# Eight-head edge attention: look-ups moved among the sums, two-step batches, 12 of 64 steps drawn by products, 14 unread products ahead of each chunk's sums

### What does this kernel compute?

```python
def _gat_conv(x, W, att_src, att_dst, bias, src, dst, heads, out_ch, concat):
    n = x.shape[0]
    h = (x @ W).reshape(n, heads, out_ch)
    a_src = jnp.einsum('nhc,hc->nh', h, att_src)
    a_dst = jnp.einsum('nhc,hc->nh', h, att_dst)
    logits = jax.nn.leaky_relu(a_src[src] + a_dst[dst], NEG_SLOPE)
    m = jax.ops.segment_max(logits, dst, num_segments=n)
    e = jnp.exp(logits - m[dst])
    denom = jax.ops.segment_sum(e, dst, num_segments=n)
    alpha = e / denom[dst]
    msgs = h[src] * alpha[:, :, None]
    out = jax.ops.segment_sum(msgs, dst, num_segments=n)
    out = out.reshape(n, heads * out_ch) if concat else out.mean(axis=1)
    return out + bias
...
h = x @ W_map + b_map
h = _gat_conv(h, W1, att_src1, att_dst1, b1, src, dst, heads=8, out_ch=8, concat=True)
h = jax.nn.elu(h)
out = _gat_conv(h, W2, att_src2, att_dst2, b2, src, dst, heads=1, out_ch=OUT_CH, concat=False)
```

### Which lines change?

The look-ups that ran in front of chunks 1 to 5 now run within the second half of the sums of the chunk before, one group every three steps or so, in one PSUM bank; VectorE compares and adds between its selections. Batches of drawn steps hold two steps instead of four, alternate between two PSUM banks (one batch fills one bank, where before one batch filled both), and have four buffers of sources and 24 narrower selections in a ring. Of a chunk's 64 steps 12 are drawn by products instead of 8 (10 of the last chunk's 56; 4 of the first as before), so GpSimd gathers 52. Fillers within the sums (`keep_busy`, results unread) remain in the last chunk alone, and 14 such products of 256 columns are issued behind the last transposes of each chunk's chain, ahead of its sums. Two register loads move ahead of a wait.

```diff
-DRAWN = (4, 8, 8, 8, 8, 8, 8)
+DRAWN = (4, 12, 12, 12, 12, 12, 10)
-RING = 12
+RING = 24
+SG = 2
+SRING = 4
+BEHIND = 12
+WARM = 14
...
-        product = lambda g: ps[:, 5 + g % 3, 0:EG * 3 * HEADS]
-        batches = [(c, s) for c in range(end + 1) for s in range(by_pool[c], size[c], EG)]
+        batches = [(c, s) for c in range(end + 1) for s in range(by_pool[c], size[c], SG)]
+        product = lambda g: ps[:, 5 + g % 3 if g < due[0] else 5, 0:EG * 3 * HEADS]
+        def pull_step(c, j):
+            total = NT * len(of_chunk[c + 1])
+            return 4 + j * (size[c] - 6) // max(total, size[c] - 6)
+
+        def look_step(c, i):
+            return size[c] // 2 + 2 + i * (size[c] - size[c] // 2 - 3) // (due[c + 1] - due[c])
...
-                sources(0)
-                for c in range(end + 1):
-                    places(due[c - 1] if c else 0, due[c])
-                    sources(c + 1)
+                sources(of_chunk[0])
+                places(0, due[0])
+                for c in range(end):
+                    soon = min(due[c + 1], due[c] + PRING)
+                    sources(of_chunk[c + 1][0:SRING])
+                    places(due[c], soon)
+                    sources(of_chunk[c + 1][SRING:])
+                    places(soon, due[c + 1])
...
+                    of = ps[:, 6 + m % 2, 0:SG * 3 * ROWS].rearrange("p (s n w) -> p s w n", n=3, w=ROWS)
+                    e.tensor_reduce(row(c)[:, s:s + SG, 0:ROWS], of, AX.X, ALU.add).then_inc(drawn, 1)
+
+                def beside_sums(c):
+
+                    ahead, looks = of_chunk[c + 1], due[c + 1] - due[c]
+                    total = NT * len(ahead)
+                    adds = [next(j for j in range(total) if pull_step(c, j) >= look_step(c, i)) + BEHIND for i in range(looks)]
+                    for j in range(total):
+                        find(ahead[j // NT], j % NT)
+                        if j >= NT and j % NT == BEHIND:
+                            draw(ahead[j // NT - 1])
+                        if j == RING:
+                            for i in range(min(HRING_T, looks)):
+                                compare(due[c] + i)
+                        for i in range(adds.count(j)):
+                            g = due[c] + adds.index(j) + i
+                            add(g)
+                            if g + HRING_T < due[c + 1]:
+                                compare(g + HRING_T)
+                    for i in range(looks):
+                        if adds[i] >= total:
+                            add(due[c] + i)
+                            if due[c] + i + HRING_T < due[c + 1]:
+                                compare(due[c] + i + HRING_T)
+                    draw(ahead[-1])
...
-                    ahead = of_chunk[c + 1]
-                    if ahead:
-                        find([(ahead[0], 0, NT)])
-                    for m, then in zip(ahead, ahead[1:]):
-                        find([(then, 0, RING)])
-                        draw(m)
-                        find([(then, RING, NT)])
-                    if ahead:
-                        draw(ahead[-1])
+                    if c < end:
+                        beside_sums(c)
...
+                    if g >= due[0]:
+                        e.wait_ge(added, g)
+                    elif g >= 3:
                         e.wait_ge(added, g - 2)
...
+                def pull(m, t):
+
+                    bank = ps[:, 6 + m % 2, 0:SG * 3 * ROWS]
+                    if t == 0:
+                        if m >= 2:
+                            e.wait_ge(drawn, m - 1)
+                        e.matmul(bank, zero[:, 0:P], zero[:, 0:SG * 3 * ROWS], start=True, stop=False, skip_group_check=True)
+                    e.wait_ge(ones, m * NT + t + 1)
+                    for s in range(SG):
+                        mm = e.matmul(bank[:, s * 3 * ROWS:(s + 1) * 3 * ROWS], one[:, (m * NT + t) % RING, s * P:(s + 1) * P],
+                                      parts[:, t].rearrange("p n w -> p (n w)"), start=False, stop=t == NT - 1,
+                                      skip_group_check=True)
+                    mm.then_inc(pulled, 1)
...
+                    ahead, looks = of_chunk[c + 1], due[min(c + 1, end)] - due[c]
+                    pulls_at = [pull_step(c, j) for j in range(NT * len(ahead))]
+                    looks_at = [look_step(c, i) for i in range(looks)]
+                    assert all(s < size[c] - 1 for s in pulls_at + looks_at)
+                    e.load(out_regs, out_r[0:1, first_step[c]:first_step[c] + 4])
+                    to = [e.snap(r, min_val=0, max_val=4 * 512) for r in out_regs]
                     if c:
                         e.load(first_regs, out_r[0:1, first_step[c]:first_step[c] + 1])
                         to_first = e.snap(first_regs[0], min_val=0, max_val=4 * 512)
+                    e.wait_ge(marks, 3 * c + 2)
+                    e.wait_ge(filled, c + 1)
...
-                        pulls = pulls_at.get(s, [])
-                        pull(pulls)
-                        if not pulls and half <= s < size[c] - 1:
-                            self.keep_busy(e, ps[:, 5, :], 1)
-
-                def look_ups(c):
+                        for j, at in enumerate(pulls_at):
+                            if at == s:
+                                pull(ahead[j // NT], j % NT)
+                        if s == half and looks:
+                            of = offsets(due[c], 1, 0)
+                        if s in looks_at:
+                            i = looks_at.index(s)
+                            if i + 1 < looks:
+                                then = offsets(due[c] + i + 1, 1, (i + 1) % 2)
+                            look_up(due[c] + i, of)
+                            of = then
+                        if c == end and half <= s < size[c] - 1:
+                            self.keep_busy(e, ps[:, 6, :], 1)
...
                 for c in range(end + 1):
-                    look_ups(c)
+                    if c == 0:
+                        look_ups()
                     line_up(c)
...
                     peaks_of(c)
                     if c == 0:
                         clear()
+                    self.keep_busy(e, ps[:, 6, :], WARM)
                     sums(c)
```

More of the change, by code:

```diff
@@ L1632, in edge_chunks @@
         parts = self.sb("edge_parts", [P, NT, 3, ROWS], BF16, st)
-        src_wide = self.sb("edge_src_wide", [P, 2, EG * P], F16, st)
-        one = self.sb("edge_one", [P, RING, EG * P], F16, st)
+        src_wide = self.sb("edge_src_wide", [P, SRING, SG * P], F16, st)
+        one = self.sb("edge_one", [P, RING, SG * P], F16, st)
         cut = self.sb("edge_cut", [P, 2, KJ, tiles, P], BF16, st)
@@ L1657, in edge_chunks @@
         place_in = [nc.alloc_semaphore(f"edge_place_in{b}") for b in range(PRING)]
-        src_in = [nc.alloc_semaphore(f"edge_src_in{b}") for b in range(2)]
+        src_in = [nc.alloc_semaphore(f"edge_src_in{b}") for b in range(SRING)]
         flat = ps[:].rearrange("p b n -> p (b n)")
@@ L1696, in _, with sources @@
             def _(e):
[L1697 to L1703, removed]
+                def sources(batch):
+                    for m in batch:
+                        c, s = batches[m]
+                        if m >= SRING:
+                            e.wait_ge(ones, (m - SRING + 1) * NT)
+                        at = (first_step[c] + s) * P
+                        e.dma_start(src_wide[:, m % SRING, :], self.src_scratch[at:at + SG * P].partition_broadcast(P)).then_inc(
+                            src_in[m % SRING], 16)
                 def places(lo, hi):
@@ L1744, in add, with find @@
                     e.tensor_reduce(on_dst[:, g * EG:(g + 1) * EG, :], of, AX.X, ALU.add).then_inc(added, 1)
[L1746 to L1756, removed]
+                def find(m, t):
+                    n = m * NT + t
+                    if t == 0:
+                        e.wait_ge(src_in[m % SRING], 16 * (m // SRING) + 16)
+                    if n >= RING:
+                        e.wait_ge(pulled, n - RING + 1)
+                    e.tensor_scalar(one[:, n % RING, :], src_wide[:, m % SRING, :], self.tile_ids[:, t:t + 1], None,
+                                    ALU.is_equal).then_inc(ones, 1)
                 def draw(m):
@@ L1830, in _ @@
                 for m in of_chunk[0]:
-                    find([(m, 0, NT)])
+                    for t in range(NT):
+                        find(m, t)
                     draw(m)
@@ L1837, in _ @@
                     n = size[c]
[L1838 to L1844, removed]
+                    if c == 0:
+                        for g in range(due[0]):
+                            compare(g)
+                            if g >= 2:
+                                add(g - 2)
+                        for g in range(due[0] - 2, due[0]):
+                            add(g)
                     e.wait_ge(added, due[c])
@@ L2004, in offsets @@
                 def offsets(g, n, turn):
```

(24 more changed lines are left out.)

### What did one profiled run look like?

How to read it: one execution, slowest core, us unless ns; L and a number is a source line. 1 busy time by engine, 2 the same in 40 slices (tenths; PEclk the granted TensorE clock), 3 DMA queues, 4 the chain that set the end, 5 groups by cost and what they waited for, 6 DMA issues and landing times. The chain is left out here.

```text
span 3678.6 us, 44598 instructions
## 1 busy us (share of the span) xinstructions
PE 2816.3 (77%) x15308; PEld 2171.2 (59%) x15308; DVE 1785.1 (49%) x4329; ACT 1373.0 (37%) x2653; POOL 901.3 (25%) x734
## 2 busy tenths in 40 slices
PE   3878878999979999999999999920534414435998
PEld 1446765777757778778778778510424404435675
DVE  6998659999766212212211111520623422444995
ACT  2673246999952211111111111300423213312797
POOL 6010250000025323223223222065052354330000
PEclk8999998999989999999999999955566656666899
DMA  3434341101033222122122210111321011101300
GB/s 110 153 112 174 152 190 41 41 37 41 1 151 144 99 81 85 63 81 86 63 81 85 89 78 32 50 39 25 88 39 29 13 40 35 22 13 63 126 32 18
DMA packets 90231, 266.52 MB, mean 72 GB/s; under 512 B 22048, under 2 KB 70007, under 8 KB 80311
## 3 DMA queue, kind: packets, MB, share of 16 engines
q1 hardware_dynamic: 74783, 238.32, 17.7%
q0 software_dynamic: 15232, 25.35, 3.2%
HBM read 232.33 MB, written 31.29 MB: 72 GB/s over the span
## 5 line engine op out<-in xcount | busy, mean ns | idle before, releaser
L3201 PE MATMUL psum<-gate_stream,parts 128*128 128x384 f32 (+1 forms) x3600 | 669.5, 344 | 8.6 <-ACT x L3241 4.4
L3201 PEld LDWEIGHTS psum<-gate_stream,parts 128*128 128x128 f32 x3600 | 632.0, 189 | 25.7 <-issue 6.1
L3306 POOL CAST gate_stream<-gate_adj 128x1920 fp32r<-128x1920 f16 (+1 forms) x200 | 371.9, 1867 | 839.5 <-PE psum L3201 829.8
L2555 PE MATMUL psum<-gat_h,gat_pair 128*128 128x129 f32 (+1 forms) x3750 | 541.3, 290 | 17.4 <-DVE gat_pair L2359 15.7
L2555 PEld LDWEIGHTS psum<-gat_h,gat_pair 128*128 128x128 f32 (+1 forms) x3750 | 457.2, 191 | 128.3 <-DVE gat_pair L2359 68.0
L1726 POOL DMA_INDIRECT edge_rows<-edge_table,src_idx x388 | 370.2, 954 | 540.1 <-PE psum L2122 362.5
L3340 DVE SCALAR_TENSOR_TENSOR gate_work<-psum,bhh,gate_work 128x384 f32<-128x384 f32 (+1 forms) x80 | 50.1, 626 | 780.2 <-PE psum L3148 762.4
L2359 DVE SCALAR_TENSOR_TENSOR gat_pair<-gat_above,gat_adj 128x512 f32<-128x512 f32 (+3 forms) x525 | 326.2, 621 | 72.0 <-ACT gat_above L2468 34.8
L2459 ACT ACTIVATE psum<-gat_ad_rows,gat_as 128x512 f32<-128x512 f32 (+3 forms) x525 | 335.0, 638 | 16.9
L2468 ACT ACTIVATE gat_above<-psum,gat_as 128x512 f32<-128x512 f32 (+3 forms) x525 | 324.5, 618 | 39.4 <-PE psum L2543 36.9
L2314 DVE SCALAR_TENSOR_TENSOR gat_acc<-gat_adj,gat_q,gat_acc 128x512 f32<-128x512 f16 (+3 forms) x497 | 328.8, 679 | 0.0
(11 more groups left out here) (517 smaller groups left out, 3940.0 us busy)
## 6 DMA issues: line engine op xcount, KB each, us to landing
gate_adj<-adj SPq DMA_DIRECT2D x35, 2400.0 KB, 8.1
gat_adj<-adj SPq DMA_DIRECT2D x8, 3200.0 KB, 10.4
gcn_adj<-adj SPq DMA_DIRECT2D x10, 2400.0 KB, 8.3
adj<-count_stage SPq DMA_DIRECT2D x196, 100.0 KB
edge_place_wide<-row_scratch SPq DMA_DIRECT2D x110, 128.0 KB
gate_adj<-adj SPq DMA_DIRECT2D x5, 2800.0 KB, 9.2
gcn_adj<-adj SPq DMA_DIRECT2D x2, 3200.0 KB, 10.3
edge_rows<-edge_table,src_idx POOLq DMA_INDIRECT x388
```

The source lines that it names most:

```text
L2555: mm = e.matmul(ps[0:p, b, a:a + D + 1], pair[:, g % 2, i * P:i * P + p], h1[:, hi, h, :], start=hi == 0 and i % 3 == 0, stop=hi == NT - 1 ...
L3201: mm = e.matmul(ps[:, f, 0:hi - lo], parts[:, t, m, f, :], stream[:, (NGG * i + t // GG) % GR, 0:windows(i), t % GG * W:(t % GG + 1) * W], ...
L3306: e.tensor_copy(stream[:, n % GR, 0:windows(i), :], cols[:, i % 2, 0:windows(i), g * GW:(g + 1) * GW]).then_inc(widened, 1)
```

### How long did it take before?

| what | value |
|---|---|
| time, median of 3 runs | 3679.84 us (3673.89 to 3681.14) |
| profiled execution, its own time | 3680.38 us |
| its span in the trace | 3678.6 us |
| TensorE busy (products) | 2816.3 us, 77% |
| VectorE busy | 1785.1 us, 49% |
| ScalarE busy | 1373.0 us, 37% |
| GpSimd busy | 901.3 us, 25% |
| granted TensorE clock, mean | 0.866 of full speed |

### Did it help?

The kernel now needs 2.2% less time.

The changed kernel takes 3597.63 us (median of 8 runs, 3588.38 to 3601.19) against 3677.13 us for the kernel before (3668.94 to 3681.14): ratio 0.9781, 95% interval 0.9769 to 0.9794, faster by some 80 us. The profiled execution has a span of 3602.0 us.

What follows compares the result with a forecast made beforehand. The prediction held that the gaps between sums were long because VectorE's adds waited for look-ups. Taking out 273 us and adding back 85 and 45 gave about -143 us: 3537 us, range 3450 to 3640.

Steps and rivals of the forecast that it cites:

- 130 us come back inside the sums: Inside the sums: about 85 us for products, selections and look-ups, plus about 45 us for overlapping the gathers.
- The change takes 273 us out of the gaps: Gaps between chunks' sums: VectorE's look-up adds, busy and idle, about 273 us over five gaps, all leave them.
- Together about +85 us: Inside the sums: 550 more products, 200 look-ups and narrower selections, less most fillers, add about 85 us.
- I add about 45 us: Sums now overlapping gathers: two 4.9 us waits left uncovered in each of five chunks, about 45 us.
- The strongest way to the other side: Sums beside gathers: hand-offs and register loads stall as look-ups did, 55 us a chunk returns, giving about 3720 us.
- The 52 gathers keep GpSimd 49 us a chunk: GpSimd: the 52 gathers left of 56 take 49 us a chunk, less than a chunk will last.
- buy some clock: Ahead of the sums: 14 products lie in a wait and raise the clock; sums ran at 0.90, gap at 0.52.

### Why was the prediction right, and where its sum was off?

The prediction was that the time falls by 143 us, as 273 us of look-ups leave the gaps between the chunks' sums and 130 us come back inside the sums. The time fell by 80 us (3677.13 to 3597.63). The direction and the reason held; both terms were too small, the first by 68 us (341 for 273), the second by 145 (275 for 130). That the time still lies within the stated 3450 to 3640 us is in part luck: the two misses offset each other.

- **Main cause of the gain.** The look-ups moved out of the gap. With them put back and all else as changed the kernel took 3698.17 us, 101 us more than with them in the sums, and 0.9% slower than the kernel before.
- **Main cause of its smallness.** GpSimd's indirect gathers keep TensorE nearly standing for most of their time, whatever work lies there: with them it did 46 products in 50 us of the sums, with plain DMAs from GpSimd in their place 480. In the kernel before, the gathers of a chunk (70 us) fell into the gap and stretched look-ups and chain; now they fall into the chain and the sums. With the gathers left out the changed kernel took 3380.18 us, with as many plain DMAs of the same size from SyncE 3379.84, from GpSimd 3369.86: some 217 to 228 us of the changed kernel's 3597.63 are this one effect (single runs). Before, a chunk lasted as long as its gathers, some 15 us from their end to the sums, and the sums (70 + 15 + 41 is 126, and 125.7 was measured); after, as long as its gathers and its sums (66 + 48 is 114, and 113.5 was measured). What came to lie under the gathers is the chain; the sums still come behind them.
- **"The change takes 273 us out of the gaps" was too low.** The six gaps lost 341 us. The chain behind the look-ups was stretched by the gathers as well: in chunks 1 to 5 it took 22 to 37 us from the end of the look-ups to the sums, and it takes 16.5 where it begins together with the gathers.
- **"Together about +85 us" for products, selections and look-ups was some 35 us too high.** Where no gather disturbs them, the sums of chunk 0 took 48.2 us against 39.8 before, 8.4 us more; six chunks' worth is 50 us.
- **"I add about 45 us" for the company of the gathers was the term that failed.** The sums of chunks 1 to 5 took 82 to 98 us, 229 us more in all than the 48.2 us of chunk 0 would make (470 less 5 x 48.2). The estimate took the 4.9 us that an add waited, in the kernel before, for two lost hand-offs a chunk. The rows said something else: of the adds' 242.8 us of idle time 183.3 were "remote" and only 22.1 for TensorE's products, and the look-up products had 74.5 of their own 83.1 us of idle time as "issue", with their operands there. A stall that belongs to the engine and not to the look-up goes with whatever is put there instead.
- **"The strongest way to the other side", that the stall comes back inside the sums, is what happened**, at some 46 us a chunk (229 over five). It did not outweigh the 341 us that the gaps lost, since the chain now runs before the stall sets in (16.6 us with the gathers beside it).
- **"The 52 gathers keep GpSimd 49 us a chunk" was a misreading.** That is GpSimd's busy time; with the 0.30 us between two gathers a batch lasts 66 us, and what waits for it waits that long.
- **The 14 products were held to "buy some clock".** They cost time: without them the kernel took 3575.81 us (ratio to the kernel before 0.9742, with them 0.9781). In chunk 1 the granted clock was 0.50, the lower of the two levels (1.2 and 2.4 GHz), while they ran, 0.96 in the 3.1 us behind them in which TensorE did nothing, and 0.50 again from 2711.6 to 2715 us, early in the sums. Over the 50 us from 2706, with TensorE busy for 11.5 of them, it was 0.53: there the clock that they bought did not last into the work.
- **Twelve drawn steps in place of eight**, which the prediction priced only as products and as GpSimd's time, cost too: with eight the kernel took 3574.25 us. Twelve steps save four gathers, 5 us of a chunk, and cost 8 us of products in the sums, and the two stand one behind the other. That is 3 us a chunk; a chunk was 5.7 us longer (113.5 against 107.8), and what makes the rest is not shown.

What slows TensorE down is not shown. That its instructions wait for their transfer is the obvious candidate, since the stall shows as "issue", and the traces speak against it, as far as the profile has every packet. In the changed kernel no packet came on the instruction queues q8 and q14 from 2706 to 2770 us; TensorE crawled until 2762 and then did 53 products in 8 us, so their instructions were there. During the crawl its products start at steps of about 0.70 us (2.1, 2.8 or 3.5 us apart), and a weight load and its own product are 0.70, 1.40 or 2.10 us apart: a steady beat and not one long wait. VectorE stood for 38.95 us in the same stretch, so TensorE is not alone in it. With 52 indirect gathers (66 us) q8 had one packet, with 51 plain DMAs of the same bytes (63 us) five, but that is about what the 75 and some 480 products of the two stretches use up. The Trainium skill ("Runtime: NRT & Kernel Launch", section "Instruction fetch mechanics") says that each engine fetches its instructions in blocks of 16 KiB over a DMA queue of its own, and that the cost of a block's boundary is mostly hidden. The trace agrees with the blocks on q8 (137 packets, 2.24 MB in the whole changed kernel), has half such blocks on q14 (89 packets, 0.72 MB), and shows these two instruction queues in all; it has no stall that must be put down to a fetch. The Trainium skill ("DMA: Bandwidth & Descriptors", section "SWDGE vs HWDGE vs iDMA") says that GpSimd's DMAs, direct and indirect, have their descriptors made by software. Both forms went over the software queue here (1631 and 1632 packets), and only the indirect one slowed TensorE, so being made by software is not enough. The plain DMAs brought consecutive rows, so scattered addresses stay as a rival to the indirect form itself.

The effect of the 14 products is measured, its mechanism is not. TensorE got 108 to 141 products into each sum ahead of its first stall without them, 30 to 42 with them. With eight drawn steps and the products in place it was 32, 132, 43, 135 and 43 in the five chunks: two levels in one kernel. What sets the place where the stall begins stays open; no run tested it.

### What carries over to other kernels?

Before work is moved out of a stalled stretch, find out whether the stall belongs to the work or to the company it keeps: "issue" time in which an engine has its operands goes with the engine. Here leaving the neighbour out, with everything else in place, measured its price at 217 us in one run. Where indirect gathers like these run, plan as if TensorE stood still for most of them: gathers and products then add up, and work moved from one to the other pays only if it is the cheaper of the two.

### What did the runs show of the hardware?

- A batch of 52 indirect gathers of 128 rows of 288 bytes each (66 us) left TensorE 46 products in 50 us where it else does 480, with no packet on the instruction queues from 2706 to 2770 us and yet full pace again from 2763. Plain DMAs of the same bytes, of consecutive rows, from GpSimd or from SyncE left its speed as it was.
- The stall sets in some time after the first gather, and not at a fixed one. In the changed kernel TensorE ran on for 25 us in the batch after chunk 0, so the chain of 16.5 us behind the sums was untouched by the gathers that start with it; without the 14 products it ran on for 35 us. In the kernel before, the look-up products began to crawl 6 us after the first gather of the gap behind chunk 2 (2942.4 to 2948.6 us).
- Fourteen unread products of 3.2 us, issued in a wait, made a kernel 14 us slower.
